# The turned probabilities read back ahead of the block loads of x, in the DMA queue of a two-layer graph kernel

## The edit

In every step of SyncE's queue the four read-backs of `prob_blocks` (with their wait for the store) now stand between the load of `x_s` and the four loads of `x_blocks` (with their wait for `xT_made`). Before, they stood behind the loads of `x_blocks`. The transfers, their sizes, buffers and semaphores are the same, and all other engines' programs are untouched.

```diff
                 if there(c + 2):
                     wait(sp, x_bo_set, p + c + 1)
                     load(p, c + 2)
+                fold_prob(p, c)
+                if there(c + 2):
                     wait(sp, xT_made, p + c + 1)
                     load_blocks(p, c + 2)
-                fold_prob(p, c)
                 wait(sp, masks_set, J * (p + c) - J)
                 wait(sp, mask_n_set, T * J * (p + c) + T * J)
                 if there(c + 2):
```

## What the kernel has to compute

```python
# x: (32, 256, 256) f32, adj: (32, 256, 256) int32
def layer0(x):
    Q, K, V = x @ Wq, x @ Wk, x @ Wv
    sc = einsum('bld,bmd->blm', Q, K) / sqrt(256)
    sc = where(adj == 0, -inf, sc)          # rows with no edge: 0
    out = einsum('blm,bmd->bld', softmax(sc), V)
    return layer_norm(x + out @ Wo + bo) * gamma0 + beta0

def layer1(h):
    parts = []
    for j in (1, 2):
        m = (adj == j).astype(f32)
        parts.append((m / (m.sum(-1, keepdims=True) + 1e-13)) @ h)
    z = relu(concatenate(parts, -1) @ W1 + b1) + h
    return layer_norm(z) * gamma1 + beta1
```

## Where the time went without the edit

| | before |
|---|---|
| median of 3 runs | 363.91 us (363.66 to 365.17) |
| the profiled execution's own time | 365.15 us |
| its span | 363.4 us |
| TensorE busy | 348.7 us (96%) |
| VectorE busy | 333.5 us (92%) |
| ScalarE busy | 329.7 us (91%) |
| GpSimd busy | 307.5 us (85%) |
| SyncE's DMA queue q1, its packets' share of 16 DMA engines | 61.4% |
| a store of `prob`, 256 KB, issue to landing | 2.2 us |
| a load of `prob_blocks`, 64 KB, issue to landing | 2.2 us |
| a load of `x_blocks`, 64 KB, issue to landing | 2.4 us |
| a mask transpose, issue to landing | 2.7 us |
| granted TensorE clock, mean | 0.996 |

### Profiler output for the unedited kernel

One profiled execution on the slowest core, in us unless ns is written; L12 is line 12 of the kernel. 1 busy time (PEld: TensorE's weight loads), 2 busy tenths in 40 slices (PEclk: granted clock), 3 DMA queues, 4 the chain that ended last, 5 costly groups with the idle time before them and its releaser, 6 DMA issues.

```text
span 363.4 us, 10103 instructions
## 1 busy us (share of the span) xinstructions
PE 348.7 (96%) x2638; PEld 332.8 (92%) x2638; DVE 333.5 (92%) x1101; ACT 329.7 (91%) x840; POOL 307.5 (85%) x387
## 2 busy tenths in 40 slices
PE   7899999999999999999999999999999999999991
PEld 7898999989999999999999999999999999999780
DVE  1798699899999999999999999999999999999887
ACT  2578889899999999999999999999999999999963
POOL 0257679988989999999999999999999989989984
PEclk9999999999999999999999999999999999999998
DMA  8747446666667776676667676676666668663203
GB/s 203 217 116 175 103 143 150 171 178 166 188 164 178 174 173 188 163 189 178 184 150 189 174 180 174 180 188 168 177 175 173 178 171 190 181 157 89 59 9 107
DMA packets 134983, 58.75 MB, mean 162 GB/s; under 512 B 101168, under 2 KB 134960, under 8 KB 134960
## 3 DMA queue, kind: packets, MB, share of 16 engines
q1 hardware_dynamic: 133856, 57.44, 61.4%
q10 hardware_dynamic: 1104, 1.05, 0.9%
HBM read 34.60 MB, written 15.47 MB: 138 GB/s over the span
## 4 chain that ended last, share of the span: by engine, by line
PE 53%; ACT 12%; SPq 8%; DMA 7%; DVE 7%; issue 6%; POOL 5%; DVEq 0%; ACTq 0%; POOLq 0%
PE bank L383 12%; PE bank L379 12%; PE bank L380 12%; PE bank L436 9%; DMA prob_blocks<-prob_scratch 4%; SPq L256 3%; ACT square L654 3%; PE bank L455 3%; PE bank L456 3%; PE bank L460 3%; SPq L271 3%; ACT prob L685 2%; ACT y L641 2%; ACT maskT L664 2%; DMA x_blocks<-in_x_dram 1%
## 5 line engine op out<-in xcount | busy, mean ns | idle before, releaser
L641 ACT ACTIVATE y<-y,affine 128x256 f32<-128x256 f32 x122 | 66.3, 594 | 4.4 <-POOL affine L1260 4.4
L380 PE MATMUL bank<-w_hi,nb_hi 128*128 128x256 f32 x248 | 64.3, 281 | 0.0
L379 PE MATMUL bank<-w_lo,nb_hi 128*128 128x256 f32 x248 | 64.2, 281 | 0.0
L654 ACT ACTIVATE square<-y,ln_sum 128x256 f32<-128x256 f32 x122 | 61.3, 504 | 2.3 <-DVE y L942 1.1
L1297 POOL TENSOR_TENSOR x_bo<-x_s,bo_r 128x512 f32<-128x512 f32 x32 | 41.5, 1297 | 13.4 <-DMA bo_r<-in_L_gnn_bo_dram 10.0
L901 DVE TENSOR_SCALAR_CACHE_REDUCE mask_n<-adj_s 128x256 bf16<-128x256 int32 x128 | 51.4, 408 | 0.3
L383 PE MATMUL bank<-w_hi,nb_lo 128*128 128x256 f32 x248 | 49.8, 282 | 0.8 <-DVE nb_lo L887 0.8
L1254 POOL TENSOR_TENSOR rstd<-var_eps,minus_half 128x2 f32<-128x2 f32 x64 | 44.6, 698 | 5.0
L380 PEld LDWEIGHTS bank<-w_hi,nb_hi 128*128 128x128 f32 x248 | 46.7, 188 | 0.0
L379 PEld LDWEIGHTS bank<-w_lo,nb_hi 128*128 128x128 f32 x248 | 46.6, 188 | 0.0
L1284 POOL TENSOR_TENSOR h_lo<-h,h_hi 128x512 fp32r<-128x512 f32 x31 | 40.2, 1298 | 7.0 <-ACT h_hi L713 6.8
(11 more groups left out here) (154 smaller groups left out, 1239.2 us busy)
## 6 DMA issues: line engine op xcount, KB each, us to landing
x_blocks<-in_x_dram SPq DMA_DIRECT2D x128, 64.0 KB, 2.4
adj_s<-in_adj_dram SPq DMA_DIRECT2D x32, 256.0 KB, 3.0
x_s<-in_x_dram SPq DMA_DIRECT2D x32, 256.0 KB, 2.8
out_dram<-y SPq DMA_DIRECT2D x31, 256.0 KB, 2.2
prob_scratch<-prob SPq DMA_DIRECT2D x27, 256.0 KB, 2.2
prob_blocks<-prob_scratch SPq DMA_DIRECT2D x108, 64.0 KB, 2.2
mask_t<-mask_n SPq DMA_TRANSPOSE x64, 2.7
w_s<-in_L_gnn_W_dram SPq DMA_DIRECT2D x1, 512.0 KB, 5.0
```

The costliest lines, as they stand in the source:

```text
L379: pe.matmul(dst, a_hi, b_lo, start=(n == 0), stop=False)
L380: pe.matmul(dst, a_hi, b_hi, start=False, stop=False)
L641: act.activation(y, y, ACT.Identity, bias=affine[:, g % 2, layer, 0, t:t + 1], scale=affine[:, g % 2, layer, 1, t:t + 1]).then_inc(norm_se ...
L654: act.activation(square[:, T * layer + t, :], ends(layer, g)[t][:, 0:D] if g >= late(layer) else y[:, t, :], ACT.Square, scale=-float(D), ...
```

## A guess before measuring

The prediction took TensorE to set the pace in the middle of the kernel, at 10.4 us a step. Its sum was 363.9 - 0.5 = 363.4 us, range 362.4 to 366.0 us.

## Timing with the edit

New time over old: 1.0211, so slower.

The changed kernel takes 372.01 us (median; 370.88 to 372.62), against 363.88 us before (363.62 to 365.17): a ratio of 1.0211, 95% interval 1.019 to 1.0232. It is slower by 2.1%; the medians lie 8.1 us apart. The profiled execution has a span of 370.7 us, where that of before had 363.4 us.

A forecast was written before the change was run, and what follows sets the result against it.

The forecast's parts named there:

- That the read-back would be issued about 2.4 us after the store: SyncE's queue: the store lands about 2.2 us after issue; read-back issued at about 191.9 instead of 192.75 us, 0.9 us earlier.
- That the blocks and transposes would come later and still be in time: Mid-kernel step: block loads 3.2 us later with 1.3 us left, transposes 1.0 us later with 0.4 us to spare.
- so the steady steps stay as they are: Mid-kernel steps: as later blocks and transposes still land in time, a step was to stay at 10.4 us.
- The strongest rival of the prediction: Later transposes or blocks miss their slot: 0.2 us stall in each of 25 steps, 368.5 us; slower given 0.22.
- That an earlier read-back could save about 0.5 us: TensorE's 1.1 us wait for the low half of the turned probabilities, 60 to 120 us: half counted as gained.

## Afterwards

### Why the prediction was wrong

**The cause.** The four reads of the stored probabilities were put ahead of the block loads of x, so the block loads no longer fill the time in which the store lands. SyncE's queue issues in order, and its wait for the store, 1.5 us a step, became part of its round. Before, the queue had 1.1 us a step to spare. In the hardware loop the round is 9.21 us of issues and gaps plus 1.36 us of wait (25.8 us in 19 steps), 10.57 us, and that is the new step; it was 10.43 us. In the chain of waits of the changed kernel SyncE's issues hold 47% and the landing of that store 17%, and TensorE 3% where it held 53%. With the output store moved into that wait, and the new order kept, the kernel took 363.94 us against 363.53 us before. With the old order and two or four small loads a step, which lengthen the queue by 1.1 and 2.1 us, it took 367.19 and 389.71 us. The length of the queue's round is what the change costs. That the queue stands still during such a wait is in the trace: nothing is issued between 182.28 us, when the load of x_s is out, and 183.82 us, when the store has landed. The Trainium skill, page "Perfetto Trace Analysis", section "DMA Instruction — HWDGE (DVE, Sync)", says that the semaphore wait of such a transfer is held in the issuing sequencer, and that the sequencer is free for the next instruction only when the profiled window ends; by that rule, the trace agrees.

**That the read-back would be issued about 2.4 us after the store: right.** In two steps of the changed kernel it was 2.50 and 2.38 us (183.82 - 181.32 and 194.47 - 192.09).

**That the blocks and transposes would come later and still be in time: wrong.** The shift was about right: the transposes start 7.0 us after the store of the probabilities where they started 5.8 us after it, 1.2 us later instead of the 1.0 us forecast. The prediction's own figures give 1.2 us as well: its block loads end at 195.8 us, where the read-back ended at 194.59 us (192.75 + 1.84). What failed is the step behind it, "so the steady steps stay as they are". The prediction compared landings with their consumers, and took the step as fixed at 10.4 us. It never added up the queue: behind the transposes stand a gap of 0.26 or 0.57 us, the output store of 0.4 us and another 0.2 us before the next store of probabilities can go. The trace of before had the answer, in its timeline and in the queue's waits from 84 to 283 us:

```profile
190.15 0.38 SPq L251 DMA_DIRECT2D x_s<-in_x_dram  x1
...
198.13 0.40 SPq L277 DMA_DIRECT2D out_dram<-y  x1
199.72 0.36 SPq L265 DMA_DIRECT2D prob_scratch<-prob  x1
```

```profile
SPq L265 <- ACT prob L685: 21.0, 20, 1.5
```

The queue waited for ScalarE 21.0 us in 20 loop steps, so its own round was 10.43 - 1.05 = 9.38 us. The new wait is the store's landing, 2.2 us, less the 1.0 us in which the store and the load of x_s are issued (190.53 - 189.51): 1.2 us. 9.38 + 1.2 = 10.6 us, more than the 10.4 us of the step. Measured were 9.21 + 1.36 = 10.57 us: the wait was longer, as the landing took 2.5 us (median), and the issues a little shorter.

**What the slow queue looks like on the engines.** From the waits of all engines, first of the kernel before, then of the changed one (us in total, times, longest):

```profile
ACT maskT L664 <- DMA mask_t<-mask_n: 0.9, 1, 0.9
```

```profile
ACT maskT L665 <- DMA mask_t<-mask_n: 10.1, 20, 1.7
```

ScalarE waits 20 times for the transposed masks. The strongest rival of the prediction, a stall of 0.2 us on ScalarE or VectorE in each of 25 steps, named this symptom, at 368.5 us (its own terms, 363.4 + 5, give 368.4). But its picture, a transfer late by a fixed distance in a step of fixed length, is not the cause: with the output store moved the transposes still start 6.8 us after the store of the probabilities, 1.0 us later than before, yet ScalarE waits for the masks 3 times and 2.3 us in all, and the time is that of before. The masks are late because the queue that issues them is.

**Why 0.14 us a step in the loop becomes 8 us.** In the traces of the two kernels, 2.6 us lie between the first and the last store of `prob` in the hardware loop, and 3.5 us in the four steps from that last store on: the rest of the loop's last step and three written-out ones. Another 1.6 us lie ahead of the loop, but that stretch differs by as much between two executions of the same instructions, so a loss there is not shown. Against the kernel with the output store moved, which has the new order too, the changed kernel takes 4.0 us more in the loop and 3.7 us more behind its last store. In those last four steps single issues of the queue are stretched, in the kernel before as well. From the timeline of before:

```profile
288.37 3.48 SPq L286 DMA_TRANSPOSE mask_t<-mask_n  x2
...
319.63 3.46 SPq L286 DMA_TRANSPOSE mask_t<-mask_n  x2
```

From the chain of waits of the changed kernel:

```profile
291.79 0.33 SPq L256
...
292.30 2.09 SPq L256
...
305.87 2.65 SPq L286
```

In the kernel before, a pair of transposes that takes 2.51 us elsewhere took 3.48 us, and the queue's slack took up about half of the 1.0 us: those two steps lasted 10.96 and 10.92 us. After, there is no slack: a block load of 2.09 instead of 0.33 us delays the step, and steps of 12.1 and 11.7 us appear (286.79, 298.90, 310.56). With the output store moved into the wait in the loop alone, the kernel was still 2.6 us slower than before, and these four steps were 2.7 us longer; with the store moved in the written-out steps alone it was 3.8 us slower, and the loop was 3.0 us longer.

**That an earlier read-back could save about 0.5 us: not seen.** TensorE's matmuls waited 1.1 us for the low half of the probabilities between 60 and 120 us, and the forecast counted half of it as saved. That wait fell to 0.2 us there, but over the whole changed kernel it grew from 1.1 to 4.1 us. With the output store moved into the wait no such wait of the matmuls is listed, over the whole kernel; still that kernel is no faster than before (ratio 1.0017, 0.9991 to 1.0042). The opposite direction does cost: with the wait moved up in the old order the read-back started 4.1 us after the store instead of 3.2 us, the loop from store to read-back to the next store became the step, and the kernel took 377.27 us.

### What to carry to other kernels

When transfers in one in-order queue change places, add up the queue's whole round, gaps and waits included, and hold it against the step, before looking at single landings: the slack is the time in which the queue waits for other engines, here 1.1 us a step. A wait for a landing costs only what no other issue fills, so put independent issues behind the store; moving one output store of 0.4 us there took back the 8 us. A busy share of 100% on the engine believed to be the limit is no proof that it still is; the chain of waits is.

### What was not expected of the hardware

The issue of a transfer is not of fixed length. From 90 to 280 us, inside the hardware loop of the changed kernel, each of 72 issues of a block load took 0.32 to 0.40 us. In the loop's last step, at 292.30 us, one took 2.09 us, and in the written-out steps behind it one transpose, at 305.87 us, took 2.65 instead of 1.2 us. Next to the block load's issue the trace has a packet of an instruction queue; from the DMA view of 292.0 to 292.6 us in the changed kernel (packets, MB, share of 16 engines):

```profile
q8 instruction: 1, 0.02, 18.0%
```

Such a packet also stands beside that transpose and beside the stretched block loads that begin at 325.82 us, and in the kernel before beside the transposes at 288.37 us. Between 100 and 280 us, inside the loop, there is none, in either kernel. The two stand side by side; no run took the fetches away, so that they cause the stretched issues is open. The Trainium skill, page "Runtime: NRT & Kernel Launch", section "Instruction fetch mechanics", says that instructions are refilled in blocks of 16 KiB and that crossing into a new block costs little that isn't hidden. The packet's 0.02 MB agrees with the size; if the stretched issue of 2.09 us belongs to the fetch, it is not hidden here.

A transfer of 32 bytes a partition took 0.5 us of queue time (1.05 us for two, 2.01 us for four), as much as a block load of 64 KB, and inside the loop the stores of 256 KB took 0.36 to 0.43 us. Among these plain transfers the number of issues counts in this queue, not their bytes; a mask transpose took 1.2 to 1.3 us.
